# A two-layer interaction network on one core: G in one piece behind each tile's slots, z2 in pieces in the next tile

## What was changed

G of every tile is now one piece. It begins in slots 22 and 23 (block 0) and the rest stands behind the slots; x1 of a block is transposed into the block's own `acc` bank instead of a `pair` bank, xkt_hi and xkt_lo have one buffer for each of the four blocks instead of two, and the groups of G go round four banks (two of `pair`, two of `ring`). z2 of the tile before comes five fields at a time behind slots 0 to 7, the MLP in slots 10 to 16. The split and the transposes of the next tile's first stage stand behind the last copy of G, for every tile. The splits of stages 1 and 2 are no longer spread over slots: each is done in one slot (4 and 10).

```diff
-            xkt_hi = sb("xkt_hi", [P, 2, COLS], F32R)
-            xkt_lo = sb("xkt_lo", [P, 2, COLS], F32R)
+            xkt_hi = sb("xkt_hi", [P, BLOCKS, COLS], F32R)
+            xkt_lo = sb("xkt_lo", [P, BLOCKS, COLS], F32R)
...
         def x1_bank(b):
-            t, n = divmod(b, BLOCKS)
-            return pair[:, X_SIDE[n] % 2, :]
+            return acc[:, b % BLOCKS, :]
-        def g_bank(b, k):
-            return pair[:, G_SIDE[b % BLOCKS][k] % 2, 0:SG * GI]
+        def g_bank(k):
+            return (pair if k < 2 else ring)[:, k % 2, 0:SG * GI]
...  # ScalarE, behind the slots of a tile
+                copy_g(b, 3)
+                turned_hi(b + 2)
+                copy_xk(b + 3)
+                copy_g(b + 1, 1)
+                turned_hi(b + 3)
+                copy_g(b + 1, 3)
+                for n in (2, 3):
+                    copy_g(b + n, 1)
+                    copy_g(b + n, 3)
...  # VectorE, in slot s
-                    if 0 < t < TILES - 1:
-                        if s in (15, 16, 17, 18):
-                            split_stage0(t + 1, s - 15)
-                        if s == NEXT_AT - AHEAD:
-                            read_stage0(t + 1, 0)
-                        if s == NEXT_AT - AHEAD + 1:
-                            read_stage0(t + 1, 1)
+                        if s == 8:
+                            copy_z(t - 1)
+                        if s == 12:
+                            relu1(t - 1)
+                        if s == 14:
+                            relu2(t - 1)
                         if s == 16:
-                            copy_z(t - 1)
+                            copy_y(t - 1)
...  # VectorE, behind the slots
+                copy_g(b, 2)
+                turned_lo(b + 2)
+                copy_g(b + 1, 0)
+                copy_g(b + 1, 2)
+                turned_lo(b + 3)
+                for n in (2, 3):
+                    copy_g(b + n, 0)
+                    copy_g(b + n, 2)
+                if t + 1 < TILES:
+                    split_stage0(t + 1)
+                    read_stage0(t + 1, 0)
+                    read_stage0(t + 1, 1)
...  # TensorE, one tile
+                turn_stage0(t, 0)
+                turn_stage0(t, 1)
+                pair_sums(first)
+                pair_sums(first + 1)
                 for s in range(SLOTS):
...
-                    if 0 < t < TILES - 1:
-                        if s == NEXT_AT - AHEAD:
-                            turn_stage0(t + 1, 0)
-                        if s == NEXT_AT - AHEAD + 1:
-                            turn_stage0(t + 1, 1)
-                    if t > 1:
-                        if s in (1, 6):
-                            turn_xk(c + (1, 3)[s // 6])
-                        if s in G_BEFORE:
-                            make_g(c + G_BEFORE[s][0], G_BEFORE[s][1])
+                    if s == 19:
+                        turn_xk(b)
+                    if s == 21:
+                        turn_xk(b + 1)
+                    if s == 22:
+                        make_g(b, 0)
+                        make_g(b, 1)
+                    if s == 23:
+                        turn_xk(b + 2)
+                        make_g(b, 2)
+                        make_g(b, 3)
+                    layer1(first + s)
                     if t > 0:
+                        if s < 8:
+                            make_z2(t - 1, 5 * s, min(5 * s + 5, M))
+                        if s in (10, 11):
+                            hidden1(t - 1, 2 * s - 20)
+                            hidden1(t - 1, 2 * s - 19)
+                        if s in (13, 14):
+                            hidden2(t - 1, s - 13)
+                        if s == 16:
+                            make_y(t - 1)
...
+                make_g(b + 1, 0)
+                make_g(b + 1, 1)
+                turn_xk(b + 3)
+                make_g(b + 1, 2)
+                make_g(b + 1, 3)
+                for n in (2, 3):
+                    for k in range(GROUPS):
+                        make_g(b + n, k)
```

More of the change, by code:

```diff
@@ L46 @@
 NP, NS = 3, 4
+ENTRIES = SLOTS + 4
+STAGE1_AT, STAGE2_AT = 8, 14
 TURNED = 4
@@ L55, in chunk_of @@
     return CHUNKS_A + (s - SLOTS_A) % 2, (s - SLOTS_A) // 2
[L58 to L81, removed]
 def sum_entry(g):
-    return ENTRY["sum", g]
+    t, s = divmod(g, SLOTS)
+    return ENTRIES * t + 2 + s + (s >= STAGE1_AT) + (s >= STAGE2_AT)
 def turn_entry(t, i):
-    return ENTRY["turn", t, i]
+    return ENTRIES * t + (0, 1, 2 + STAGE1_AT, 3 + STAGE2_AT)[i]
 def last_slot(b):
@@ L94, in last_slot @@
     return SLOTS * t + SLOTS_A + 2 * n + 1
[L98 to L104, removed]
 SPLITS = 10
@@ L220, in x1_bank @@
         def x1_bank(b):
-            t, n = divmod(b, BLOCKS)
-            return pair[:, X_SIDE[n] % 2, :]
-        def g_bank(b, k):
-            return pair[:, G_SIDE[b % BLOCKS][k] % 2, 0:SG * GI]
-        z2_bank, h1_bank, h2_bank, y_bank = (pair[:, i % 2, :] for i in (Z2_SIDE, H1_SIDE, H2_SIDE, Y_SIDE))
+            return acc[:, b % BLOCKS, :]
+        def g_bank(k):
+            return (pair if k < 2 else ring)[:, k % 2, 0:SG * GI]
+        z2_bank, h1_bank, h2_bank, y_bank = (pair[:, i % 2, :] for i in range(4))
         block = ctx.enter_context(nc.Block())
@@ L318, in turned_hi @@
                 act.wait_ge(xk_turned, b + 1)
-                if b >= 2:
-                    act.wait_ge(g_ready, GROUPS * (b - 1))
-                nc.scalar.copy(xkt_hi[:, b % 2, :], x1_bank(b)).then_inc(xkt_hi_ready, 1)
+                if b >= BLOCKS:
+                    act.wait_ge(g_ready, GROUPS * (b - BLOCKS + 1))
+                nc.scalar.copy(xkt_hi[:, b % BLOCKS, :], x1_bank(b)).then_inc(xkt_hi_ready, 1)
             def copy_g(b, k):
@@ L326, in copy_g @@
                 nc.scalar.copy(gs[:, :, at:at + SG],
[L327 to L340, removed]
@@ L341, in _ @@
-            square(1)
-            for t in range(TILES):
-                first, b, c = SLOTS * t, BLOCKS * t, BLOCKS * (t - 1)
-                for s in range(SLOTS):
-                    if s + AHEAD < SLOTS or 0 < t < TILES - 1:
-                        square(first + s + AHEAD)
[L347 to L350, removed]
-                    if 0 < t < TILES - 1:
-                        if s == NEXT_AT - AHEAD:
-                            read_stage0(t + 1, 0)
-                        if s == NEXT_AT - AHEAD + 1:
-                            read_stage0(t + 1, 1)
-                    if t > 1:
[L357 to L368, removed]
@@ new lines, in copy_g @@
+                               g_bank(k).rearrange("h (e i) -> h i e", e=SG)).then_inc(g_odd, 1)
+            for t in range(TILES):
+                first, b = SLOTS * t, BLOCKS * t
+                read_stage0(t, 0)
+                read_stage0(t, 1)
+                square(first)
+                square(first + 1)
+                for s in range(SLOTS):
+                    if s == 5:
+                        read_late(t, 2)
+                    if s == 11:
+                        read_late(t, 3)
+                    if s + AHEAD < SLOTS:
+                        square(first + s + AHEAD)
@@ L371, in _ @@
                     if s == 20:
+                        turned_hi(b)
                         copy_xk(b + 1)
@@ L374, in _ @@
                         copy_xk(b + 2)
[L375 to L382, removed]
+                        turned_hi(b + 1)
+                        copy_g(b, 1)
+                copy_g(b, 3)
[7 more added lines that the diff above has]
+                    copy_g(b + n, 3)
         @block.vector
@@ L414, in _, with split_stage0 @@
             nc.vector.memset(xdiag[:, :, :, :].bitcast(F32), 0.0).then_inc(edges_set, 1)
-            def split_stage0(t, i):
+            def split_stage0(t):
                 done = SPLITS * t
                 e = emb_u[:, t, :, :, :]
[L419 to L437, removed]
@@ L439, in split_stage1 @@
-            def split_stage1(t, i):
+                dve.wait_ge(rows0[t], 16 * N0)
+                if t == 0:
+                    dve.wait_ge(edges_set, 1)
+                else:
+                    dve.wait_ge(ring_full, turn_entry(t - 1, 1) + 1)
+                nc.vector.tensor_copy(split0_u[:, :, :, 0:N0].bitcast(F32R), e[:, :, :, 0:N0]).then_inc(split_step, 1)
+                if t > 0:
+                    dve.wait_ge(split_step, done)
+                nc.vector.tensor_tensor(prod_u, e[:, :, :, 0:NPR], e[:, :, :, PR_STEP:PR_STEP + NPR],
+                                        ALU.mult).then_inc(split_step, 1)
@@ L440, in split_stage1 @@
+                dve.wait_ge(split_step, done + 1)
+                nc.vector.tensor_tensor(split0_u[:, :, :, N0:2 * N0], e[:, :, :, 0:N0], split0_u[:, :, :, 0:N0],
+                                        ALU.subtract).then_inc(split_step, 1)
+                dve.wait_ge(split_step, done + 2)
+                nc.vector.tensor_copy(split0_u[:, :, :, PR_HI:PR_HI + NPR].bitcast(F32R), prod_u).then_inc(split_step, 1)
```

(276 more changed lines are left out.)

## The program it belongs to

```python
e = jnp.stack([tbl_0[ids[:, 0]], ..., tbl_38[ids[:, 38]]], axis=1)   # 512 x 39 x 16
x0 = xk = e
for W in (W0, W1):                                                   # to 128 channels each
    Wr = W.reshape(39, xk.shape[1], 128)
    xk = jnp.einsum('bid,bjd,ijh->bhd', x0, xk, Wr)
    outs.append(xk)
z = jnp.sum(jnp.concatenate(outs, axis=1), axis=-1)                  # 512 x 256
h = jnp.concatenate([z, dense_ctx], axis=1)
h = jnp.maximum(h @ W_top1 + b_top1, 0.0)
h = jnp.maximum(h @ W_top2 + b_top2, 0.0)
y = h @ W_top3
```

## The kernel as it stood

| what | value |
|---|---|
| median of 3 runs (lowest to highest) | 295.8 us (294.19 to 295.92) |
| the profiled execution: time, span | 296.11 us, 294.3 us |
| TensorE clock over the span, granted | 0.959 |
| busy: PE, DVE, ACT, POOL | 73%, 53%, 49%, 55% |
| chain that ended last: PE, POOL, issue, ACT, DVE | 41%, 34%, 13%, 5%, 4% |

### Profiler output for the unedited kernel

The page is one execution under the profiler, slowest core; times in us unless marked ns, Lnnn a source line. Parts: engine busy times, 40 slices in busy tenths (PEclk is TensorE's granted clock), DMA queues, the critical chain, the costliest instruction groups (busy, mean ns, idle before and its releaser), DMA issues.

```text
span 294.3 us, 3617 instructions
## 1 busy us (share of the span) xinstructions
PE 216.2 (73%) x1220; PEld 177.4 (60%) x1220; DVE 155.0 (53%) x281; ACT 145.1 (49%) x281; POOL 161.7 (55%) x162
## 2 busy tenths in 40 slices
PE   0300178997767899600998979999997999977894
PEld 0300155675545589500976868997786899855793
DVE  7665248874454864003465776457577644534102
ACT  1000077997336876400278776466877665733100
POOL 5777777777777777777777777777500000000000
PEclk9999999999996999965699999999999999999999
DMA  6860010036001002700000010361000025000000
GB/s 230 294 219 7 6 8 6 7 106 88 7 6 9 7 6 95 98 7 7 6 8 7 8 7 8 108 82 9 5 1 3 0 86 92 2 0 2 0 2 0
DMA packets 16596, 12.11 MB, mean 41 GB/s; under 512 B 11874, under 2 KB 15266, under 8 KB 16451
## 3 DMA queue, kind: packets, MB, share of 16 engines
q1 hardware_dynamic: 11154, 9.92, 12.6%
q0 software_dynamic: 4992, 1.29, 5.7%
q10 hardware_dynamic: 432, 0.68, 0.7%
HBM read 9.25 MB, written 2.62 MB: 40 GB/s over the span
## 4 chain that ended last, share of the span: by engine, by line
PE 41%; POOL 34%; issue 13%; ACT 5%; DVE 4%; DMA 2%; DVEq 0%; ACTq 0%
POOL emb L274 34%; PE pair L728 9%; PE acc L680 4%; PE acc L681 4%; PE acc L683 4%; PE ring L667 4%; PE pair L718 3%; PE pair L748 3%; DVE xkt_lo L513 2%; ACT xkt_hi L321 2%; PE pair L720 2%; PE pair L719 2%; PE pair L738 2%; PE pair L739 1%; PE pair L740 1%
## 5 line engine op out<-in xcount | busy, mean ns | idle before, releaser
L274 POOL DMA_INDIRECT emb<-in_tbl,idx x156 | 160.5, 1029 | 48.8 <-issue 47.2
L306 ACT ACTIVATE squares<-ring 128x512 f32<-128x512 f32 x96 | 58.2, 606 | 65.3 <-PE ring L667 64.7
L508 DVE TENSOR_TENSOR sq_lo<-squares,sq_hi 128x512 fp32r<-128x512 f32 x96 | 66.3, 691 | 43.7 <-ACT squares L306 23.3
L309 ACT ACTIVATE sq_hi<-ring 128x512 fp32r<-128x512 f32 x96 | 58.1, 605 | 0.0
L667 PE MATMUL ring<-xt,sel 96*128 96x512 f32 (+1 forms) x96 | 43.6, 458 | 7.3 <-ACT xt L297 3.5
L680 PE MATMUL acc<-sq_hi,w_hi 128*128 128x512 f32 x96 | 41.3, 430 | 0.0
L728 PEld LDWEIGHTS pair<-gs,w_sb 128*128 128x128 f32 x312 | 38.0, 191 | 4.0 <-issue 2.4
L683 PE MATMUL acc<-sq_lo,w_hi 128*128 128x512 f32 x96 | 39.6, 412 | 0.5 <-DVE sq_lo L508 0.5
L728 PE MATMUL pair<-gs,w_sb 128*128 128x128 f32 x312 | 38.6, 275 | 1.3 <-issue 0.8
L681 PE MATMUL acc<-sq_hi,w_lo 128*128 128x512 f32 x96 | 39.3, 409 | 0.0
L718 PE MATMUL pair<-xdiag,xkt_hi 128*128 128x320 f32 x64 | 22.6, 353 | 12.0 <-DVE xkt_lo L513 8.8
(11 more groups left out here) (67 smaller groups left out, 265.7 us busy)
## 6 DMA issues: line engine op xcount, KB each, us to landing
spill<-gparts SPq DMA_DIRECT2D x4, 640.0 KB, 4.2
xdiag<-spill SPq DMA_DIRECT2D x32, 80.0 KB
emb<-in_tbl,idx POOLq DMA_INDIRECT x156, 2.5
w_sb<-in_w SPq DMA_DIRECT2D x1, 2496.0 KB, 9.5
wt_sb<-in_wt SPq DMA_DIRECT2D x2, 512.0 KB, 10.4
gs<-in_w_pairs SPq DMA_DIRECT2D x2, 448.0 KB, 5.4
gs<-in_sel ACTq DMA_DIRECT2D x1, 384.0 KB, 5.1
gs<-in_inc ACTq DMA_DIRECT2D x1, 213.0 KB, 6.2
```

The lines of the kernel that those rows point to most:

```text
L274: pool.indirect_dma_start(out=emb[:, t, f * D:(f + 1) * D], out_offset=None, in_=tables[f], in_offset=bass.IndirectOffsetOnAxis(ap=idx[:, ...
L306: nc.scalar.activation(squares[:, g % NP, :], ring[:, q % RING, :], ACT.Square).then_inc(squared, 1)
L309: nc.scalar.activation(sq_hi[:, g % NS, :], ring[:, q % RING, :], ACT.Square).then_inc(sum_read, 1)
L508: nc.vector.tensor_tensor(sq_lo[:, g % NS, :], squares[:, g % NP, :], sq_hi[:, g % NS, :].bitcast(F32), ALU.subtract).then_inc(lo_ready, 1)
```

## Forecast, written ahead of the run

Bounds: gathers until tile 2 starts, then one core's TensorE, ScalarE, VectorE chain. First layer product 145.5, tile 2 ends near 196, tile 3 (7 + 42 + 7.5) 252, z2 and MLP 271, plus 1.8 beside the span: 273 us, between 263 and 286.

## On the chip

Faster: a run takes 4.1% less time than it did.

The changed kernel takes 283.4 us (median of 4, 282.6 to 285.0) where the kernel before took 295.75: a ratio of 0.9585 (95% interval 0.9546 to 0.9625), 4.2% faster. The profiled execution took 283.19 us with a span of 281.4 us and a mean granted clock of 0.964.

The account below looks back on a forecast made before the run.

Parts of the forecast that it names:

- G behind the slots: Behind the slots of tiles 2 and 3: three blocks of G left, on four banks, 7.5 us instead of 17.0.
- which wait goes: Tile 1, slot 15: VectorE's in-order wait for tile 2's first rows, landing at 137.5 us, leaves the end-setting path.
- the end: After tile 3's G, at 252 us: z2 and the MLP take 18.8 us as before, to 271.
- The bare start of a tile: Split, transposes, first sums and squares exposed at each tile start: about 8 us, 7 for tile 3.
- that the gather still sets the start of tile 2: Tile 1 finishes slots and G before rows land at 137.5 us; tile 2's first layer product comes at 145.5.
- the size of the slots: Tile 2: 26.5 us for 14 slots, ten at 1.21 us, one block of G, some 41 us; tile 3: 42.
- the term of 2 us: Tile 2: 2 us added for a clock at 0.5 after the wait; the tile ends near 196.
- the forecast span of 271: Span's end after the last z2 and MLP: 271 us; 273 with the 1.8 us beside the span.
- The rival that did not come: Exposed starts idle TensorE; clock at 0.5 through slots 0 to 7 costs tiles 2, 3 about 16 us each: near 305; slower 0.07.
- a price of this kind: Tile 3 adds 7 us for its exposed start, 42 for slots and 7.5 for G, ending at 252.

## Review

### Why the prediction was right in its direction and sized the gain too large

The forecast was 273 us, the measured time 283.4.

**Main cause of the measured gain, 12.4 us: no tile waits inside its slots for the rows of the next one, and G behind the slots is short enough to pay for that.** In the kernel before, VectorE stood for 18.7 us in slot 15 of tile 1 until the rows of tile 2 landed at 137.5 us, and TensorE behind it for 16.7 us. The proof is a pair: with the rows of tile 2 loaded early, the kernel before fell from 295.75 to 278.6 us, and the changed kernel stayed at 283.8. Where rows are early, the old form is the faster one. The second half has a proof of its own: with G on two banks instead of four and nothing else changed, the changed kernel took 295.1 us, no faster than the kernel before; and the kernel before with G in one piece behind every tile, on its two banks with its old turns and z2 in its old slots, took 301.5 us.

**Right: which wait goes, and the end.** The forecast named VectorE's wait for the rows in slot 15 of tile 1, and the 18.8 us from the start of the last z2 to the end; measured 18.8 (262.64 to 281.4). The bare start of a tile, forecast at 8 us for tile 2 and 7 for tile 3, is 5.9 and 6.0 from the end of the last G product to the first layer product (145.8 to 151.7 and 203.9 to 209.9 us), so a little less than forecast.

**Failed step: that the gather still sets the start of tile 2.** The forecast had tile 1 finished before its landing at 137.5 us, and the first layer product of tile 2 8 us behind it, at 145.5. Measured: 151.7, because tile 1's own work ended only at 145.8. Its first layer product starts at 93.4, its z2 slots take over 2 us each, and it has G to do as well. I had read its slots as hidden behind the gather, and they are the path: with the rows of tile 2 loaded early the changed kernel took 283.8 us, no less than the 283.4 without. 6.2 us of the error.

**Failed step: the size of the slots.** Forecast 41 us and 2 for the clock in tile 2, 42 in tile 3; measured 46.2 (151.7 to 197.9) and 46.3. Waits of TensorE in the slots of tile 2, from 152 us on (us in total, times, longest):

```profile
PE acc L606 <- ACT xk L287: 1.5, 2, 1.0
PE ring L584 <- ACT sq_hi L281: 1.0, 2, 0.6
PE acc L600 <- DVE sq_lo L443: 0.5, 1, 0.5
```

These 3.0 us recur in tile 3 to a tenth. The first 6.0 us of the slots were granted 0.72 of the clock in tile 2 and 0.73 in tile 3, by my estimate 1.7 and 1.6 us lost; in tile 2 the term of 2 us covers that. My sum took the old slots with z2 and the MLP, where TensorE waited for almost nothing, and added bare squares. It had no term for VectorE's splits standing in one slot, ScalarE's late reads ahead of the square, and x1's turns in slots 19 to 23. With the first two put back the changed kernel took 279.55 us, 3.8 less, but only 1.6 of that lies in tiles 2 and 3; the wait for x1's copies (xk, 1.5 us a tile) stayed in that run, and no run took it away. 7.5 us of the error in tiles 2 and 3 together, of which the waits are 6.1.

**Sized too large: G behind the slots.** Forecast 7.5 us, measured 6.0 and 5.9 (the last slot's product to the last G product), at 0.44 us a group without waits. That gives 3 us back in two tiles. With 1 us less for the start of tile 3 and 0.5 more for the last copy the terms add up to about the 10 us between the forecast span of 271 and the 281.4.

**The rival that did not come:** the clock at 0.5 (the lower of its two levels, 1.2 of 2.4 GHz) through slots 0 to 7 of tiles 2 and 3. It was lower only at their start (0.72 and 0.73 over the first 6.0 us of their slots; from 160 to 210 us it was 0.98 to 1.00).

**What the gain cost:** tiles 2 and 3 became slower, 58.1 us from slot 22 to slot 22 instead of 52.7 and 51.2; the forecast, with 56.5 us for tile 3, had a price of this kind in it. From slot 22 to the next tile's first layer product it takes 14.9 and 15.0 us where it took 3.6, since G and the start now stand bare; from there to slot 22 it takes 43.2 us instead of 49.1 and 47.6. No run took the bare start away alone, so this is read from the trace and not shown by a run.

**Open:** what of the gain is due to x1's turns in `acc` rather than to the banks. The changed kernel with two banks kept the turns, and its last product of G began 11.2 us behind slot 22, where the old turns on two banks needed 17.3; both the turns and block 0 in slots 22 and 23 lie in that difference. The new places of z2 and the MLP were not tried alone either.

### What to carry to other kernels

A wait for a slow producer, placed in the middle of a software pipeline, stops every engine whose list it stands in. Look up when the data land for every tile, not only for the one that waits today: when tile 1 alone was freed, tile 2 ran into the next landing at 190.9 us and the time was 296.3 us, no gain. Such a wait can be put between tiles if what then stands bare is short; count the banks that the bare part goes round, since a group that is copied out needs a round trip (here 1.36 us for two groups on two banks, 0.88 on four). And when a stretch is said to hide behind a gather, add up the stretch itself.

### What the runs showed of the hardware

TensorE's clock fell in tile 0 of the changed kernel, which waits for no gather by then: behind two waits of 1.0 and 1.75 us, with four transposes and three products between them, the granted clock is 0.62 from 52.0 to 56.5 us, and again from 62.6 to 67.0 (0.61) behind waits of 0.6 and 1.7. Both stretches are a mixture of the two levels: products come 0.43 us apart at the lower one (1.2 GHz) and 0.23 at the upper (2.4 GHz). The kernel before, with waits of 0.4 and 0.8 us in the first of these places, kept 1.00 there. The changed kernel with its splits spread again has the same two waits at 0.4 and 0.8 us, and its clock was 1.00 from 44 to 72 us. Windows of the changed kernel:

```profile
52.00:56.50 4.50, 4.37 (x12) 3.50 (x13) 2.53 (x4) 2.78 (x6) 3.59 (x4) 0.62 0.11 7
62.60:67.00 4.40, 4.35 (x12) 3.48 (x13) 2.08 (x3) 2.58 (x6) 3.49 (x4) 0.61 0.63 114
```

The engine shows 97 and 99% busy, since 12 products fill each stretch at this clock: a busy share does not tell a slow stretch from a full one; the column of the clock does.
